# Row attention with head pairs: reordered engine programs, and the halves of the exponentials added on GpSimd before the row sums

**Trace summary.** The page is one execution under the profiler, slowest core; times in us unless marked ns, Lnnn a source line. Parts: engine busy times, 40 slices in busy tenths (PEclk is TensorE's granted clock), DMA queues, the critical chain, the costliest instruction groups (busy, mean ns, idle before and its releaser), DMA issues. The chain is left out here.

```text
span 4494.1 us, 121554 instructions
## 1 busy us (share of the span) xinstructions
PE 4084.1 (91%) x35360; PEld 3364.3 (75%) x35360; DVE 2974.4 (66%) x10981; ACT 3164.0 (70%) x6214; POOL 1884.9 (42%) x3120
## 2 busy tenths in 40 slices
PE   7999999999999999999799958999969996799998
PEld 5777777677777777677577748999857785699997
DVE  4665665665666665665699924777769996177778
ACT  4666666666666666666699935777769996377777
POOL 4333343333333334333344402555554442055556
PEclk8999999999999999999899979999989998899999
DMA  4555555555555555555388879999636776999984
GB/s 115 142 142 147 143 142 146 143 142 146 145 142 144 145 141 145 146 142 136 109 232 234 232 251 344 334 341 334 215 122 204 229 230 208 351 340 334 334 293 137
DMA packets 728658, 910.16 MB, mean 203 GB/s; under 512 B 49056, under 2 KB 413088, under 8 KB 724384
## 3 DMA queue, kind: packets, MB, share of 16 engines
q1 hardware_dynamic: 728480, 908.26, 67.5%
HBM read 471.87 MB, written 234.88 MB: 157 GB/s over the span
## 5 line engine op out<-in xcount | busy, mean ns | idle before, releaser
L251 DVE TENSOR_REDUCE at_row_max<-at_bank_s 128x2 f32<-128x512 f32 x1024 | 701.8, 685 | 293.2 <-PE at_bank_s L368 293.0
L317 ACT ACTIVATE at_pT<-at_bank_sT 128x512 f32<-128x512 f32 x1024 | 581.8, 597 | 42.2 <-PE at_bank_sT L380 35.7
L380 PE MATMUL at_bank_sT<-at_packed 128*128 128x256 f32 x2048 | 520.8, 336 | 0.7 <-ACT at_pT L317 0.5
L225 POOL TENSOR_TENSOR at_var_eps<-at_mean_var,at_eps 128x2 f32<-128x2 f32 x256 | 50.4, 197 | 1083.4 <-DVE at_mean_var L298 1083.4
L324 ACT ACTIVATE at_parts<-at_bank_kq 128x1024 fp32r<-128x1024 f32 x256 | 262.3, 1024 | 303.2 <-PE at_bank_kq L404 303.2
L368 PE MATMUL at_bank_s<-at_packed 96*128 96x256 f32 x2048 | 425.4, 307 | 10.4 <-DMA at_packed<-at_parts 1.0
L219 POOL TENSOR_SCALAR at_xn<-at_x_in,at_mean_var,at_rstd 128x128 f32<-128x128 f32 x512 | 404.1, 798 | 0.5
L292 DVE RECIPROCAL at_recip<-at_bank_o 128x8 f32<-128x8 f32 x256 | 53.1, 208 | 521.7 <-PE at_bank_o L453 521.7
L380 PEld LDWEIGHTS at_bank_sT<-at_packed 128*128 128x128 f32 x2048 | 328.5, 190 | 43.7 <-issue 2.0
L337 ACT ACTIVATE at_heads<-at_bank_o 128x512 f32<-128x512 f32 x256 | 152.8, 597 | 280.1 <-PE at_bank_o L388 280.1
L368 PEld LDWEIGHTS at_bank_s<-at_packed 96*128 96x128 f32 x2048 | 313.8, 191 | 41.7 <-issue 22.4
(11 more groups left out here) (206 smaller groups left out, 11428.9 us busy)
## 6 DMA issues: line engine op xcount, KB each, us to landing
at_packed<-at_parts SPq DMA_DIRECT2D x1024, 192.0 KB, 3.3
ab<-po_ab_out SPq DMA_DIRECT2D x16, 4096.0 KB, 23.3
to_a_in<-ab SPq DMA_DIRECT2D x128, 512.0 KB, 5.2
to_b_in<-ab SPq DMA_DIRECT2D x128, 512.0 KB, 6.8
ab<-pi_ab_out SPq DMA_DIRECT2D x16, 4096.0 KB, 23.6
ti_a_in<-ab SPq DMA_DIRECT2D x128, 512.0 KB, 5.1
ti_b_in<-ab SPq DMA_DIRECT2D x128, 512.0 KB, 6.9
at_x_in<-in_x SPq DMA_DIRECT2D x256, 128.0 KB, 2.9
```

What stands on the lines that cost most here:

```text
L251: nc.vector.tensor_reduce(row_max[s.buf(0)][:, :, h], bank_s[h % 2][:].rearrange("p (t k) -> p t k", t=QT), AX_X, ALU.max).then_inc(row_ma ...
L317: nc.scalar.activation(pT[s.buf(-1)][pair][:, t, :, :].rearrange("p h q -> p (h q)"), bank_sT[t][:], ACT.Exp, scale=SCALE).then_inc(p_set, 1)
L380: last = nc.tensor.matmul(bank_sT[t][:, i * T:(i + 1) * T], packed[b][:, h, KEYS, t * P:(t + 1) * P], packed[b][:, h, QUERIES, :], start=T ...
```

**Old kernel.**

| | us |
|---|---|
| median of 3 runs | 4492.9 (4492.31 to 4498.38) |
| the profiled execution's own time | 4495.93 |
| span of its profile | 4494.1 |

**Task.**

```python
def L0(z, ln_g, ln_b, w_qkv, b_qkv, w_proj, b_proj):      # z: (1, 256, 256, 128) f32
    mu = jnp.mean(z, axis=-1, keepdims=True)
    var = jnp.mean(jnp.square(z - mu), axis=-1, keepdims=True)
    zn = (z - mu) * jax.lax.rsqrt(var + EPS) * ln_g + ln_b
    qkv = (zn @ w_qkv + b_qkv).reshape(B, L1, L2, 3, 4, 32)
    q, k, v = (qkv[..., i, :, :] for i in range(3))
    attn = jax.nn.softmax(jnp.einsum('brqhd,brkhd->brhqk', q, k) / sqrt(32), axis=-1)
    out = jnp.einsum('brhqk,brkhd->brqhd', attn, v).reshape(B, L1, L2, D)
    return z + (out @ w_proj + b_proj)
x = L0(x, ...)
x = L1(x, ...)        # two triangle multiplications; the change does not touch them
```

**Change tried.** The sums of the exponentials: GpSimd adds the two key halves of `pT` (t = 0 and t = 1) of each pair of heads into a new tile `p_sum`, two additions of 128x512 elements in a slot. TensorE multiplies ones with `p_sum`, 4 matmuls of 256 columns where it had 8. The last steps of a row get one more slot: the projected row is added and stored a slot later (BEHIND 5). On TensorE the turning of the sums stands between the two halves of the next slot's transposed scores, and the matmuls that turn the reciprocals back stand behind the last of the transposed scores and write the second half of `bank_v` (before: `bank_o`). VectorE takes the second maximum right behind the first, the reciprocals ahead of the third, and the statistics of the layer norm behind the fourth. ScalarE does the first exponential ahead of the split of the keys and queries, and negates the maxima ahead of copying the heads. `x_in` and `x_res` have 4 buffers for 2, with their loads' waits loosened. Left out of the diff below are the buffer numbers, semaphores and SyncE waits that follow from this.

```diff
-        x_in = [sb(f"x_in{i}", [P, QT, D]) for i in range(2)]
+        x_in = [sb(f"x_in{i}", [P, QT, D]) for i in range(4)]
...
+        p_sum = [[sb(f"p_sum{i}{pair}", [P, 2 * T]) for pair in range(H // 2)] for i in range(2)]
...
-        AHEAD, BEHIND, LOOP_FROM = 5, 4, 8
+        AHEAD, BEHIND, LOOP_FROM = 5, 5, 8
...
-    if s.has(-2):
-        b = s.buf(-2)
-        pool.wait_ge(res_loaded[b], (s.turn(-2) + 1) * 16)
-        wait(pool, y_set, s.row(-3))
-        nc.gpsimd.tensor_tensor(x_bias[b][:], x_res[b][:], proj_bias[:].rearrange("p (a c) -> p a c", a=1).to_broadcast([P, QT, D]),
+    if s.has(-3):
+        b, b4 = s.buf(-3), s.buf(-3, 4)
+        pool.wait_ge(res_loaded[b4], (s.turn(-3, 4) + 1) * 16)
+        wait(pool, y_set, s.row(-4))
+        nc.gpsimd.tensor_tensor(x_bias[b][:], x_res[b4][:], proj_bias[:].rearrange("p (a c) -> p a c", a=1).to_broadcast([P, QT, D]),
                                 ALU.add).then_inc(x_bias_set, 1)
     if s.has(3):
         b = s.buf(3)
         for t in range(QT):
-            last = nc.gpsimd.tensor_scalar(xn[b][:, t, :], x_in[b][:, t, :], mean_var[b][:, t, 0:1], rstd[b][:, t:t + 1],
+            last = nc.gpsimd.tensor_scalar(xn[b][:, t, :], x_in[s.buf(3, 4)][:, t, :], mean_var[b][:, t, 0:1], rstd[b][:, t:t + 1],
                                            ALU.subtract, ALU.mult)
         last.then_inc(xn_set, 1)
+    if s.has(-1):
+        for pair in range(H // 2):
+            halves = pT[s.buf(-1)][pair][:].rearrange("p t h q -> p t (h q)")
+            pool.wait_ge(p_set, s.row(-1) * UNITS + QT * (pair + 1))
+            wait(pool, pv_done, s.row(-2))
+            nc.gpsimd.tensor_tensor(p_sum[s.buf(-1)][pair][:], halves[:, 0, :], halves[:, 1, :], ALU.add).then_inc(p_added, 1)
...
     maximum(0)
+    maximum(1)
     if s.has(-3):
-        dve.wait_ge(recip_turned, s.row(-2))
-        wait(dve, proj_done, s.row(-3))
-        nc.vector.tensor_tensor(attT[:], bank_o[:, SUM], heads[:, OUT], ALU.mult).then_inc(att_set, 1)
-    maximum(1)
+        dve.wait_ge(sums_turned, s.row(-2))
+        nc.vector.reciprocal(recip[:], bank_o[:, SUM].rearrange("p (t h d) -> p t h d", t=QT, h=H)[:, :, :, 0]).then_inc(recip_set, 1)
+    if s.has(-4):
+        b = s.buf(-4)
+        dve.wait_ge(proj_done, s.row(-3))
+        dve.wait_ge(x_bias_set, s.row(-3))
+        wait(dve, y_stored[b], s.turn(-4) * 16)
+        nc.vector.tensor_tensor(y[b][:], bank_v[:, QT * D:2 * QT * D].rearrange("p (t c) -> p t c", t=QT), x_bias[b][:],
+                                ALU.add).then_inc(y_set, 1)
+    maximum(2)
     if s.has(2):
         b = s.buf(2)
         dve.wait_ge(hi_split, s.row(3))
...
             dve.wait_ge(packed_moved[s.buf(0, 4)], (s.turn(0, 4) + 1) * (16 * PACK_DMAS))
         nc.vector.tensor_tensor(parts[b][:, K_LO:Q_LO - 1:Q_LO - K_LO, :], bank_kq[:].rearrange("p (a t) -> p a t", a=2),
                                 parts[b][:, K_HI:Q_HI + 1:Q_HI - K_HI, :].bitcast(F32), ALU.subtract).then_inc(lo_split, 1)
-    maximum(2)
-    if s.has(-3):
-        b = s.buf(-3)
-        dve.wait_ge(proj_done, s.row(-2))
-        dve.wait_ge(x_bias_set, s.row(-2))
-        wait(dve, y_stored[b], s.turn(-3) * 16)
-        nc.vector.tensor_tensor(y[b][:], bank_v[:, QT * D:2 * QT * D].rearrange("p (t c) -> p t c", t=QT), x_bias[b][:],
-                                ALU.add).then_inc(y_set, 1)
+    maximum(3)
     if s.has(4):
         b = s.buf(4)
-        dve.wait_ge(x_loaded[b], (s.turn(4) + 1) * 16)
+        dve.wait_ge(x_loaded[s.buf(4, 4)], (s.turn(4, 4) + 1) * 16)
         for t in range(QT):
-            last = nc.vector.bn_stats(stats[b][:, t, :], x_in[b][:, t, :])
+            last = nc.vector.bn_stats(stats[b][:, t, :], x_in[s.buf(4, 4)][:, t, :])
         last.then_inc(stats_set, 1)
-    maximum(3)
+    if s.has(-3):
+        dve.wait_ge(recip_turned, s.row(-2))
+        wait(dve, proj_done, s.row(-3))
+        nc.vector.tensor_tensor(attT[:], bank_v[:, QT * D:2 * QT * D], heads[:, OUT], ALU.mult).then_inc(att_set, 1)
     if s.has(0):
         b = s.buf(0)
         if s.has(4):
...
         nc.vector.tensor_copy(max_hl[b][:, :, 0:2 * H:2], row_max[b][:]).then_inc(max_hi_set, 1)
         dve.wait_ge(max_hi_set, s.row(1))
         nc.vector.tensor_tensor(max_hl[b][:, :, 1:2 * H:2], row_max[b][:], max_hl[b][:, :, 0:2 * H:2], ALU.subtract).then_inc(max_split, 1)
-    if s.has(-2):
-        dve.wait_ge(sums_turned, s.row(-1))
-        nc.vector.reciprocal(recip[:], bank_o[:, SUM].rearrange("p (t h d) -> p t h d", t=QT, h=H)[:, :, :, 0]).then_inc(recip_set, 1)
...
+    exps(0)
     if s.has(2):
         act.wait_ge(kq_done, s.row(3))
         if s.has(0):
             act.wait_ge(packed_moved[s.buf(0, 4)], (s.turn(0, 4) + 1) * (16 * PACK_DMAS))
         nc.scalar.activation(parts[s.buf(2)][:].rearrange("p (a n) t -> p a n t", a=2)[:, :, 0:BLOCKS:2, :],
                              bank_kq[:].rearrange("p (a n t) -> p a n t", a=2, n=1).to_broadcast([P, 2, 2, T]), ACT.Identity).then_inc(hi_split, 1)
-    exps(0)
     exps(1)
     exps(2)
...
-    if s.has(-2):
-        act.wait_ge(pv_done, s.row(-1))
-        wait(act, att_set, s.row(-2))
-        nc.scalar.activation(heads[:], bank_o[:], ACT.Identity).then_inc(heads_copied, 1)
     if s.has(0):
         act.wait_ge(maxT_done, s.row(1))
         nc.scalar.activation(packed[s.buf(0, 4)][MAX_ROWS, :, QUERIES, :],
                              bank_T[MAX_ROWS, T:2 * T].rearrange("p (a t) -> p a t", a=1).to_broadcast([HD, H, T]), ACT.Copy,
                              scale=-1.0).then_inc(neg_max_set, 1)
+    if s.has(-2):
+        act.wait_ge(pv_done, s.row(-1))
+        wait(act, att_set, s.row(-2))
+        nc.scalar.activation(heads[:], bank_o[:], ACT.Identity).then_inc(heads_copied, 1)
...
     scores(0)
-    if s.has(-3):
-        pe.wait_ge(recip_set, s.row(-2))
-        for t in range(QT):
-            for h in range(H):
-                last = nc.tensor.matmul(bank_o[HD * h:HD * (h + 1), T + t * P:T + (t + 1) * P], recip[:, t, h:h + 1].to_broadcast([P, HD]),
-                                        ident[:], start=True, stop=True)
-        last.then_inc(recip_turned, 1)
     if s.has(2):
         pe.wait_ge(zT_copied, s.row(3))
         wait(pe, lo_split, s.row(2))
         for i, cols in enumerate((slice(D, 2 * D), slice(0, D))):
             last = nc.tensor.matmul(bank_kq[:, i * T:(i + 1) * T], w[:, cols], zT[s.buf(2)][:], start=True, stop=True)
         last.then_inc(kq_done, 1)
+    scores(1)
     scoresT(0)
-    scores(1)
     if s.has(-3):
-        pe.wait_ge(att_set, s.row(-2))
+        pe.wait_ge(heads_copied, s.row(-2))
+        for t in range(QT):
+            last = nc.tensor.transpose(bank_o[:, T + t * P:T + (t + 1) * P], heads[:, T + t * P:T + (t + 1) * P], ident[:])
+        last.then_inc(sums_turned, 1)
+    scoresT(1)
+    if s.has(-4):
+        pe.wait_ge(att_set, s.row(-3))
         if s.has(1):
             pe.wait_ge(v_copied, s.row(2))
-        elif s.has(-4):
-            pe.wait_ge(y_set, s.row(-3))
+        elif s.has(-5):
+            pe.wait_ge(y_set, s.row(-4))
         for t in range(QT):
             last = nc.tensor.matmul(bank_v[:, (QT + t) * D:(QT + t + 1) * D], attT[:, t * P:(t + 1) * P], wp[:], start=True, stop=True)
         last.then_inc(proj_done, 1)
-    scoresT(1)
     scores(2)
+    scoresT(2)
     scores(3)
-    scoresT(2)
     if s.has(3):
         pe.wait_ge(xn_set, s.row(4))
         if s.has(-1):
...
             last = nc.tensor.transpose(bank_T[:, t * P:(t + 1) * P], xn[s.buf(3)][:, t, :], ident[:])
         last.then_inc(zT_done, 1)
     scoresT(3)
+    if s.has(-3):
+        pe.wait_ge(recip_set, s.row(-2))
+        if s.has(-4):
+            pe.wait_ge(y_set, s.row(-3))
+        elif s.has(1):
+            pe.wait_ge(v_copied, s.row(2))
+        for t in range(QT):
+            for h in range(H):
+                last = nc.tensor.matmul(bank_v[HD * h:HD * (h + 1), (QT + t) * D:(QT + t + 1) * D], recip[:, t, h:h + 1].to_broadcast([P, HD]),
+                                        ident[:], start=True, stop=True)
+        last.then_inc(recip_turned, 1)
     if s.has(-2):
         pe.wait_ge(p_set, s.row(-1) * UNITS)
-        wait(pe, att_set, s.row(-2))
+        wait(pe, recip_set, s.row(-2))
         weighted(OUT, lambda t, h: v[s.buf(-2, 4)][:, t, h, :])
-        weighted(SUM, lambda t, h: ones[:]).then_inc(pv_done, 1)
+        pe.wait_ge(p_added, s.row(-1) * (H // 2))
+        for h in range(H):
+            last = nc.tensor.matmul(bank_o[HD * h:HD * (h + 1), SUM], ones[:], p_sum[s.buf(-2)][h // 2][:, (h % 2) * T:(h % 2 + 1) * T],
+                                    start=True, stop=True)
+        last.then_inc(pv_done, 1)
...
-        if not s.has(-3):
-            wait(pe, v_copied, s.row(2))
-        wait(pe, y_set, s.row(-2))
+        if s.has(-3):
+            pe.wait_ge(att_set, s.row(-2))
+        wait(pe, v_copied, s.row(2))
         for t in range(QT):
```

(28 more changed lines are left out.)

**Effect.**

| | median us | runs | lowest to highest |
|---|---|---|---|
| before | 4493.65 | 4 | 4492.31 to 4498.38 |
| after | 4335.26 | 4 | 4334.53 to 4339.85 |

The account below looks back on a forecast made before the run. TensorE was taken to pace attention. Per slot, 0.44 us from fewer matmuls plus the reordering's gain, less 0.1 to 0.2 us, gave net 0.47 us: 256 x 0.47 = 120 us, so 4373 us, range 4330 to 4440.

Parts of the forecast that it names:

- the additions take 0.44 us a slot off TensorE, 113 us: Attention's matmuls with ones: adding key halves first leaves 4 of 8, saving 0.44 us on pacing TensorE, 256 x 0.44 = 113 us.
- It fits, off the path: GpSimd in attention: two additions, 2.56 us a slot, bring its work to 5.8 of some 7.25 us, off the path.
- the slot of 7.73 us: Attention: one slot, between starts of the matmuls with ones, takes 7.73 us; over 256 rows some 1980 us.
- the reordering's share: TensorE's 0.27 us wait before turning the reciprocals back goes with a whole slot between steps, some 50 us at most.
- What was forecast as a loss: 0.1 to 0.2 us a slot returns: VectorE's maxima and statistics come closer, and the fourth transposed score awaits the second exponential.
- The way to slower: GpSimd's in-order loop, about 6.7 us, stretched to 8.0 us by late exponentials or slower additions: about 4560 us; slower, chance 0.08.

**Why the prediction was right in its time and wrong in two of its steps.**

The prediction gave 4373 us with a range of 4330 to 4440; measured were 4335 us. Two errors lie behind that, and they partly cancel: the additions were to give 113 us and cost 69, the reordering was to give 50 us at most and gave 228. That the time fell inside the range, 5 us from its lower end, is luck.

**The main cause of the outcome.** The reordering made the kernel faster, and the additions on GpSimd made it slower. With the reordering alone the kernel took 4266.3 us, 228 us less than before (4494.5); the additions then cost 69 us (4335.3). Without the reordering they made the kernel 57 us slower than before (4551.3 us). Of the reordering's gain 106 us come with the earlier load of the residual rows alone (4388.5 us).

**Step that failed: "the additions take 0.44 us a slot off TensorE, 113 us".** (A slot is one step of the pipeline, in which each engine does its share of several rows; the 256 rows take some 256 of them.) Half of the matmuls with ones did go. But the additions run just when VectorE turns the last maximum into bf16, and VectorE's copy, SBUF to SBUF, does not proceed while GpSimd's addition runs: it took 937 ns in the mean of 100 us of attention instead of 174, and ended with the addition in each slot read. With one addition in place of two, over before the copy began, the copy took 0.16 us and the kernel 4267.2 us. TensorE needs the turned maxima at that point; from the start of the matmuls with ones to them it was 0.88 us with 8 matmuls and no additions, and 1.11 us with 4 matmuls and additions. The Trainium skill, page "SBUF — State Buffer", section "SBUF: two separate sides", states that VectorE and GpSimd share one pair of ports, which whichever starts first keeps for the whole instruction, against a VectorE operation in a two-port mode or, where GpSimd reads SBUF, one with two SBUF inputs. The runs agree on what is held, and until when; that the copy ran in a two-port mode is the page's account, and no run here shows an addition that waits for VectorE. With the copy written as a reduction the conversion took 0.155 us and the two-input subtraction behind it was held instead, 0.77 us in the median against 0.17 us, and the kernel took 4278.4 us. By either operation the addition itself kept its 1.28 us.

**"It fits, off the path".** GpSimd did have the time, and its addition took 1.279 us where 1.278 was forecast. The 58% of the span in which it is busy say nothing of what it holds up in another engine. That was the missing term.

**Step that failed: the slot of 7.73 us, and the reordering's share.** The forecast took one slot for all. A turn of the loop holds four, which took 7.74, 8.48, 7.98 and 8.63 us; the mean is 8.21. In the long slots GpSimd waited up to 1.1 us for the residual row's load, ahead of the normalisation on which TensorE's transposes wait. The residual rows in four buffers, used a slot later, alone took the kernel to 4388.5 us, 106 us faster. The diff showed that edit, and the forecast did not price it. It priced the reordering at 50 us at most, from the one wait for the reciprocal; it was 228 us. Some 120 us of these are left for the rest of it, taken as a difference. The wait for the reciprocal within the slot (0.27 us a slot in three of four) is part of that; the other parts were not run one by one, and the shares need not add up.

**What was forecast as a loss.** The turned maxima did become a wait of TensorE (135.5 us in the whole trace, 0.53 us a slot), as the forecast had it, but not because a shorter slot brings VectorE closer: without the additions, at a still shorter slot of 7.29 us, that wait is absent. The fourth transposed score does wait for the second exponential, 0.34 us a slot, with the additions and without; the forecast gave 0.1 to 0.2 us to this and the maxima together.

**The way to slower** was a loop through GpSimd's late normalisation. It did not come about: TensorE waited 6.6 us for normalised rows in the whole execution, against 85.4 us before. What mattered was a VectorE instruction held while the addition ran, not the order of GpSimd's program.

**What to carry to other kernels.**

Before work goes to an idle GpSimd, look at which short VectorE copies and two-input operations on SBUF fall into its new busy time, and who waits for them: a copy of 8 elements a partition can take as long as the addition (1.27 us beside 1.26). Read the length of a slot over a whole turn of an unrolled loop, not from one slot; the longer ones here held 106 us that one early load gave back. Four heads' matmuls here went to separate output partitions, and taking away the second matmul of two heads alone saved nothing: 0.88 us with 6 matmuls as with 8.

**What the runs showed of the hardware that was not expected.**

- A held VectorE instruction shows as a long one, with no idle time ahead of it (0.88 and 1.27 us for the conversion of 128x8 elements in the slots shown, 0.16 to 0.17 us when free). Rows of waits do not name it; what gives it away is a mean far above that of the same shape elsewhere, and an end that falls on the end of GpSimd's instruction (1209.81 and 1209.78).
- A reduction from SBUF with one input ran beside the same addition unhindered (0.155 us), and so did the statistics (281 ns in the mean, before 278).
- 6 matmuls with ones took the 0.88 us of 8, as two of the four heads still had two each.
- The idle time that the row shows ahead of a matmul (0.50 us) was less than what the wait cost from start to start: with half of the 0.88 us for the 4 matmuls, 1.11 - 0.44 = 0.67 us, an estimate.
